# Attention output projection from rounded high and low parts

## The edit

The contexts are kept as a rounded high part (`mixed_hi`) and the remainder (`mixed_lo`), and the projection's weights as `w_out[:, c, 0]` and `w_out[:, c, 1]`. Per group of 128 rows one matmul multiplies the high contexts by both parts of the weights (384 columns) and a second the low contexts by the high weights (192 columns). ScalarE writes all high parts, VectorE all low parts and adds both halves of the result. The weights are loaded and split by GpSimd, ahead of its work on `w_mix`; the raw copy lies in staging space that `mix_raw` and `mixed_lo` use later, and two of the staging buffers for the QKV weights move to the place where `w_out` goes.

```diff
--- before.py
+++ after.py
@@ -250,7 +250,7 @@
         ps = lambda name, shape: ctx.enter_context(nc.psum_tensor(name, shape, F32))
         sem = lambda name: ctx.enter_context(nc.semaphore(f"attn_{name}"))
         w_q, w_k, w_v = keep["w_qkv"]
-        w_out_main, w_out_pairs = keep["w_proj"]
+        w_out = keep["w_proj"]
         b_qk = sb("b_qk", [P, 2 * QKV // P])
         b_v = sb("b_v", [P, QKV])
         b_proj = sb("b_proj", [P, D])
@@ -271,12 +271,23 @@
         pt = sb("pt", [P, 2, QUAD, P])
         v_flat = sb("v_flat", [P, QKV])
         v_rows = sb("v_rows", [P, UNIT, GROUPS, D])
-        mixed_rows = sb("mixed_rows", [P, KTILES, P])
+        mixed_hi = sb("mixed_hi", [P, KTILES, P], F32R)
         v_raw = v_rows[:, :, :, :].rearrange("p b g d -> p (b g d)")
         stage_base = aligned(nc.sbuf_base)
-        stage = [(sb(f"stage_main{i}", [P, QKV])[:, :], sb(f"stage_tail{i}", [TAIL, QKV])[:, :]) for i in range(2)]
+        sb("stage_space", [P, 2 * 3 * D + 3 * D])
+        mixed_lo = nc.alloc_sbuf_tensor_at("mixed_lo", [P, KTILES, P], F32R, offset=aligned(nc.sbuf_base))
+        sb("mixed_lo_space", [P, KTILES * P + 8])
+        assert 4 * KTILES * D <= nc.sbuf_base - stage_base
+        proj_raw = nc.alloc_sbuf_tensor_at("proj_raw", [P, KTILES, D], F32, offset=stage_base)
+        staged = lambda name, rows, at: nc.alloc_sbuf_tensor_at(name, [rows, QKV], F32, offset=at)[:, :]
+        stage = [(staged("stage_main0", P, keep["w_proj_base"]), staged("stage_tail0", TAIL, keep["w_proj_base"] + 4 * QKV)),
+                 (staged("stage_main1", P, keep["w_proj_base"] + 8 * QKV), staged("stage_tail1", TAIL, stage_base))]
         stage.append((v_raw[:, 0:QKV], v_raw[0:TAIL, QKV:2 * QKV]))
         neg_max = sb("neg_max", [P, QUADS, QUAD])
         sums = sb("sums", [P, QUADS, QUAD])
@@ -353,6 +364,8 @@
         inverse_ready = Signal(sem("inverse_ready"), QUADS)
         probs_ready = Signal(sem("probs_ready"), QUADS)
         mixed = Signal(sem("mixed"), QUADS, lent=QUADS)
+        mains_hi, tails_hi, half_added = Signal(sem("mains_hi"), QUADS), Signal(sem("tails_hi"), UNIT), Signal(sem("half_added"), UNIT)
+        proj_raw_loaded, proj_hi, proj_lo = (sem(f"proj_{n}") for n in ("raw_loaded", "hi", "lo"))
         mains_taken = Signal(sem("mains_taken"), QUADS, lent=1)
         tails_mixed = Signal(sem("tails_mixed"), UNIT, lent=UNIT)
         tails_taken = Signal(sem("tails_taken"), UNIT, lent=1)
@@ -436,8 +449,6 @@
             sp.wait_ge(token_rows[0], 16 * UNIT)
             load_weights(W_K)
             load_weights(W_Q)
-            for w, name in zip(keep["w_proj"], ("w_proj_main", "w_proj_tail")):
-                sp.dma_start(w[:, :, :], dram[name].rearrange("p (c n) -> p c n", n=D)).then_inc(keep["w_proj_loaded"], 16)
             move_v(0, -1, -1 - QK_SLOTS)
             for turn in range(UNITS):
                 Place.last = turn == UNITS - 1
@@ -479,7 +490,15 @@
             mix_hi, mix_lo, mix_stack = keep["w_mix"]
             pool.wait_ge(low_ready, 1)
-            pool.wait_ge(weights_lo[W_Q], VCUTS)
+            for w in (W_V, W_K, W_Q):
+                pool.wait_ge(weights_lo[w], VCUTS)
+            pool.dma_start(proj_raw[:, 0:CHUNKS, :], dram["w_proj_main"].rearrange("p (c n) -> p c n", n=D)).then_inc(proj_raw_loaded, 16)
+            pool.dma_start(proj_raw[:, CHUNKS:KTILES, :], dram["w_proj_tail"].rearrange("p (c n) -> p c n", n=D)).then_inc(proj_raw_loaded, 16)
+            pool.wait_ge(proj_raw_loaded, 32)
+            nc.gpsimd.tensor_scalar(w_out[:, :, 0, :], proj_raw[:, :, :], 1.0, 1.0, ALU.mult, ALU.mult).then_inc(proj_hi, 1)
+            pool.wait_ge(proj_hi, 1)
+            nc.gpsimd.tensor_tensor(w_out[:, :, 1, :], proj_raw[:, :, :], raw(w_out[:, :, 0, :]), ALU.subtract).then_inc(proj_lo, 1)
+            pool.wait_ge(proj_lo, 1)
             for part, (to, of) in enumerate(((slice(0, P), slice(0, MAIN)), (slice(0, TAIL), slice(MAIN, D)), (slice(TAIL, P), slice(MAIN, D)))):
                 pool.dma_start(mix_raw[to, min(part, 1), :], dram["w_mix"][of, :]).then_inc(mix_loaded, 16)
             pool.wait_ge(mix_loaded, 48)
@@ -504,7 +523,7 @@
             turns({"I": normalise, "H": weight_his})
-        out_of = lambda b: ps_scores[:, b, :, :].rearrange("p j k -> p (j k)")[:, 0:D]
+        out_of = lambda b: ps_scores[:, b, :, :].rearrange("p j k -> p (j k)")[:, 0:2 * D]
         pairs_of = lambda part: ps_pairs[part, :].rearrange("p (g k) -> p g k", g=GROUPS)
         @block.tensor
@@ -609,14 +628,14 @@
                 if part == 0:
                     pe.wait_ge(mains_taken.sem, mains_taken.at(turn, (b + 1) * (QUADS // UNIT) - 1))
                     if b == 0:
-                        pe.wait_ge(keep["w_proj_loaded"], 32)
+                        pe.wait_ge(proj_lo, 1)
                     pe.wait_ge(exps_ready.sem, exps_ready.at(turn, QUADS - UNIT + b))
                 if part == CHUNKS * OUTS // KTILES:
                     pe.wait_ge(tails_taken.sem, tails_taken.at(turn, b))
                 for c in range(part * KTILES // OUTS, (part + 1) * KTILES // OUTS):
-                    w = w_out_main[:, c] if c < CHUNKS else w_out_pairs[:, c - CHUNKS]
-                    last = nc.tensor.matmul(out_of(b), mixed_rows[:, c, :], w, start=c == 0, stop=c == KTILES - 1)
+                    nc.tensor.matmul(out_of(b), mixed_hi[:, c, :], w_out[:, c, :, :], start=c == 0, stop=False)
+                    last = nc.tensor.matmul(out_of(b)[:, 0:D], mixed_lo[:, c, :], w_out[:, c, 0, :], start=False, stop=c == KTILES - 1)
                 if part == OUTS - 1:
                     last.then_inc(out_filled.sem, 1)
@@ -630,9 +649,18 @@
             part = slice(0, P) if half is None else slice(half * TAIL, (half + 1) * TAIL)
             return ring[part, bank(slot), 0:UT].rearrange("p (g t) -> p g t", t=GROUP)
-        def by_group(kinds, at, groups):
+        def by_group(mixed_rows, kinds, at, groups):
             return mixed_rows[:, kinds, at:at + groups * GROUP].rearrange("p c (g t) -> p g c t", t=GROUP)
+        def mains_of(n, mixed_rows):
+            return by_group(mixed_rows, slice(0, CHUNKS), n % (QUADS // UNIT) * QUAD * GROUP, QUAD)
+        def tails_of(mixed_rows):
+            return by_group(mixed_rows, slice(CHUNKS, KTILES), 0, GROUPS)
+        from_mixed = lambda: ps_mixed[:, :, :].rearrange("p j (c t) -> p j c t", t=GROUP)
+        from_pairs = lambda: pairs_of(slice(0, P)).rearrange("p g (c t) -> p g c t", t=GROUP)
         @block.scalar
         def _(act):
@@ -680,7 +708,12 @@
                 if n % (QUADS // UNIT) == 0:
                     act.wait_ge(out_filled.sem, out_filled.at(turn, b - 1))
                 act.wait_ge(mixed.sem, mixed.at(turn, n))
-                nc.scalar.activation(by_group(slice(0, CHUNKS), n % (QUADS // UNIT) * QUAD * GROUP, QUAD), ps_mixed[:, :, :].rearrange("p j (c t) -> p j c t", t=GROUP), ACT.Copy).then_inc(mains_taken.sem, 1)
+                nc.scalar.activation(mains_of(n, mixed_hi), from_mixed(), ACT.Copy).then_inc(mains_hi.sem, 1)
+            def take_tails(turn, b, slot, hi, source):
+                act.wait_ge(out_filled.sem, out_filled.at(turn, b - 1))
+                act.wait_ge(tails_mixed.sem, tails_mixed.at(turn, b))
+                nc.scalar.activation(tails_of(mixed_hi), from_pairs(), ACT.Copy).then_inc(tails_hi.sem, 1)
             def mixer_his(turn, part, slot, hi, source):
                 act.wait_ge(ring_filled.sem, ring_filled.at(turn, slot))
@@ -698,7 +731,7 @@
                 act.dma_start(keep["norm"][row][:, :], dram[name].to_broadcast([P, D])).then_inc(keep["ln1_loaded"], 16)
             act.dma_start(keep["b_qk"][:, :], dram["b_mix_qk"]).then_inc(keep["b_qk_loaded"], 16)
             weight_his(W_K)
-            turns({"Y": mixer_his, "S": exps, "X": split_x, "T": turned_probs, "Q": take_qk, "R": take_mains, "W": lambda *_: weight_his(W_Q)})
+            turns({"Y": mixer_his, "S": exps, "X": split_x, "T": turned_probs, "Q": take_qk, "R": take_mains, "E": take_tails, "W": lambda *_: weight_his(W_Q)})
         @block.vector
         def _(dve):
@@ -809,10 +842,15 @@
                 dve.wait_ge(exps_ready.sem, exps_ready.at(turn, n))
                 nc.vector.reciprocal(inverse[:, n, :], sums[:, n, :]).then_inc(inverse_ready.sem, 1)
-            def take_tails(turn, b, slot, hi, source):
-                dve.wait_ge(out_filled.sem, out_filled.at(turn, b - 1))
-                dve.wait_ge(tails_mixed.sem, tails_mixed.at(turn, b))
-                nc.vector.tensor_copy(by_group(slice(CHUNKS, KTILES), 0, GROUPS), pairs_of(slice(0, P)).rearrange("p g (c t) -> p g c t", t=GROUP)).then_inc(tails_taken.sem, 1)
+            def mains_low(turn, n, slot, hi, source):
+                dve.wait_ge(mains_hi.sem, mains_hi.at(turn, n))
+                if (turn, n) == (0, 0):
+                    dve.wait_ge(proj_lo, 1)
```

(14 more changed lines are left out.)

## What the kernel has to compute

```python
_layernorm(x) = (x - mean) / sqrt(var + 1e-5)

# token and position embedding, then a layer norm            -> h    (16, 128, 192)
# attention, 8 heads of 192, softmax over the 128 keys of a sequence
qkv = x @ W_qkv + b_qkv                      # 192 -> 3 * 1536
energy = einsum('bhqd,bhkd->bhqk', q, k)
attn = softmax(energy) / sqrt(192)
out = einsum('bhal,bhlv->bhav', attn, v)     # the contexts
out = out.reshape(b, n, 8 * 192)
return out @ W_proj + b_proj                 # the output projection: 1536 -> 192

h = h + attention(_layernorm(h))
h = h + feed_forward(_layernorm(h))          # a second attention, an MLP, four experts
```

## Where the time went without the edit

| | before |
|---|---|
| median of 3 runs | 840.09 us (839.72 to 840.8) |
| the profiled execution | 838.52 us, span 836.8 us |
| PE, DVE, ACT, POOL busy | 93%, 63%, 57%, 31% |
| 36 to 76 us | PE busy 33.25 of 40.00, PEclk 0.91 |
| 76 to 410 us | PE busy 322.14 of 334.00, DVE 179.96, ACT 152.73, PEclk 1.00 |
| first scores, PE L572 x8 at 51.57 us | 2.05 us, idle before 3.52 |
| second scores, PE L572 x8 at 63.63 us | 1.06 us |
| `I0` on POOL at 59.79 us | 1.74 us, idle before 9.67 |
| PE L592 waiting for the copy L683, 76 to 410 us | 2.0 us in 2 times, at 394.27 (1.19) and 404.65 (0.78) |
| last projection, PE L619 | starts at 406.79 us |
| ACT copy L683, DVE copy L815, DVE subtract L1615 | mean 603, 692, 838 ns |

### One profiled run, no edit

How to read it: one execution, slowest core, us unless ns; L and a number is a source line. 1 busy time by engine, 2 the same in 40 slices (tenths; PEclk the granted TensorE clock), 3 DMA queues, 4 the chain that set the end, 5 groups by cost and what they waited for, 6 DMA issues and landing times.

```text
span 836.8 us, 16398 instructions
## 1 busy us (share of the span) xinstructions
PE 776.7 (93%) x5968; PEld 702.9 (84%) x5968; DVE 527.8 (63%) x1404; ACT 476.3 (57%) x1292; POOL 263.3 (31%) x479
## 2 busy tenths in 40 slices
PE   0779999999999999999789999999989999999998
PEld 0679989898989989898668888878888888888987
DVE  5964454446464554755689887764688676675665
ACT  2635363544435453544189789997446656655654
POOL 7322020201011020202257455556293070070160
PEclk9989999999999999999999999999999999999999
DMA  8813333331414233435310020000220000000000
GB/s 227 228 27 77 86 77 76 86 77 53 94 35 104 48 77 76 86 76 160 93 39 2 2 59 11 20 2 2 67 85 1 20 0 20 20 1 1 20 1 20
DMA packets 37504, 47.22 MB, mean 56 GB/s; under 512 B 4720, under 2 KB 32624, under 8 KB 37424
## 3 DMA queue, kind: packets, MB, share of 16 engines
q1 hardware_dynamic: 35040, 42.42, 20.7%
q0 software_dynamic: 944, 2.16, 1.0%
q10 hardware_dynamic: 1440, 1.59, 0.9%
HBM read 30.43 MB, written 15.73 MB: 55 GB/s over the span
## 4 chain that ended last, share of the span: by engine, by line
PE 39%; ACT 4%; DVE 4%; POOL 2%; issue 1%; DMA 1%; SPq 0%; DVEq 0%; ACTq 0%
PE mix_ring L1392 12%; PE mix_scores L1407 8%; PE mix_scores L1408 4%; PE mix_ring L1334 2%; ACT mix_probs L1442 2%; PE mix_ring L1279 2%; PE mix_ring L1346 2%; PE mix_scores L1268 1%; PE mix_ring L1240 1%; PE mix_ring L1305 1%; POOL mix_probs L1174 1%; PE mix_ring L1296 1%; PE mix_ring L1347 1%; DMA stage<-in_w 1%; PE mix_ring L1311 1%
## 5 line engine op out<-in xcount | busy, mean ns | idle before, releaser
L496 POOL TENSOR_SCALAR attn_probs<-attn_probs,attn_inverse 128x128 f32<-128x128 f32 x128 | 48.6, 380 | 299.3 <-DVE attn_inverse L810 291.6
L1615 DVE TENSOR_TENSOR mix_hid_lo<-mix_gelu,mix_hid_hi 128x512 fp32r<-128x512 f32 x96 | 80.3, 838 | 67.2 <-ACT mix_hid_hi L1495 66.4
L1407 PE MATMUL mix_scores<-mix_w,mix_hid_hi 128*128 128x384 f32 x384 | 115.9, 359 | 0.2
L1491 ACT ACTIVATE mix_gelu<-mix_ring,mix_b 128x512 f32<-128x512 f32 x96 | 65.7, 685 | 86.0 <-PE mix_ring L1392 79.9
L1408 PE MATMUL mix_scores<-mix_w,mix_hid_lo 128*128 128x192 f32 x384 | 96.5, 251 | 0.0
L1174 POOL TENSOR_SCALAR mix_probs<-mix_probs,mix_inverse 128x128 f32<-128x128 f32 x192 | 72.2, 399 | 57.0 <-DVE mix_inverse L1573 57.0
L669 ACT ACTIVATE attn_probs<-ps_scores,attn_neg_max 128x128 f32<-128x128 f32 x128 | 45.4, 366 | 73.5 <-DVE attn_neg_max L806 73.5
L1407 PEld LDWEIGHTS mix_scores<-mix_w,mix_hid_hi 128*128 128x128 f32 x384 | 72.2, 188 | 5.3 <-DVE mix_hid_lo L1615 0.8
L1408 PEld LDWEIGHTS mix_scores<-mix_w,mix_hid_lo 128*128 128x128 f32 x384 | 73.1, 190 | 3.3
L1442 ACT ACTIVATE mix_probs<-mix_scores,mix_neg_max 128x128 f32<-128x128 f32 x192 | 67.9, 395 | 1.9 <-DVE mix_neg_max L1565 1.8
L1208 POOL TENSOR_SCALAR bias_part<-mix_b,mix_gates 128x192 f32<-128x192 f32 x64 | 38.3, 616 | 93.9 <-DVE mix_gates L1651 92.7
(11 more groups left out here) (301 smaller groups left out, 2348.9 us busy)
## 6 DMA issues: line engine op xcount, KB each, us to landing
v_rows<-attn_v_flat SPq DMA_DIRECT2D x16, 768.0 KB, 3.8
attn_v_rows<-v_rows SPq DMA_DIRECT2D x128, 96.0 KB, 3.8
stage<-in_w SPq DMA_DIRECT2D x5, 576.0 KB, 6.0
stage<-in_w SPq DMA_DIRECT2D x10, 192.0 KB, 3.3
stage<-in_w SPq DMA_DIRECT2D x5, 384.0 KB, 4.4
attn_stage_main<-in_w_qkv SPq DMA_DIRECT2D x2, 768.0 KB, 11.5
h_rows<-hin SPq DMA_DIRECT2D x8, 192.0 KB, 2.0
mix_h<-h_rows SPq DMA_DIRECT2D x4, 384.0 KB, 3.3
```

Of the source, the lines that this page charges most:

```text
L496: last = nc.gpsimd.tensor_scalar(probs[:, n, j, :], probs[:, n, j, :], inverse[:, n, j:j + 1], float(D) ** -0.5, ALU.mult, ALU.mult)
L1407: nc.tensor.matmul(ps_out[:, b, 0:2 * D], hid_hi[:, i % 3, tile], w2[:, c, :, :], start=c == 0, stop=False)
L1491: nc.scalar.activation(gelu[:, i % 2, :], ring[:, bank("L1", i), :], ACT.Gelu, bias=b1[:, f * HC + c:f * HC + c + 1]).then_inc(chunk_read, 1)
L1615: nc.vector.tensor_tensor(hid_lo[:, i % 3, :], gelu[:, i % 2, :], raw(hid_hi[:, i % 3, :]), ALU.subtract).then_inc(lo_ready, 1)
```

## Measured

Run time went up by 0.56%.

The changed kernel took 843.61 us (median of 11 runs, 842.22 to 846.11) against 839.72 us before in the same comparison: a ratio of 1.0056, 95% interval 1.0043 to 1.0069, so 0.56% slower. The profiled execution of the changed kernel has a span of 841.9 us, that of before 836.8: the 5.1 us between them are taken apart here.

What follows compares the result with a forecast made beforehand. The prediction took TensorE to bound the attention stage. Its terms, -7.9 (saving) + 6 (start) + 3 (half clock) + 4 (last turn) + 1 (other turns), sum to +6 us, so 846 us, range 840 to 851.

Steps and rivals of the forecast that it cites:

- The saving: Attention stage's projection: 384 and 192 column pairs every 0.285 us against 0.326 in float32; 7.9 us less over 192 groups.
- The start: Start of the attention stage: GpSimd's weight set-up moves TensorE's first transposes from 63.17 to about 69 us, costing 6 us.
- Half clock behind the idle stretch: At the first scores: an idle stretch longer than 3.5 us again brings matmuls at half the clock, 3 us more.
- The last turn: Last attention turn: subtractions add 0.85 us twice, and the last projection's wait adds 2.3 us; together 4 us.
- The turns between: Other attention turns: VectorE's extra 33 us and the second residual add hide but for about 1 us.

## Review

### Why the prediction came out right, and where its steps did not

The forecast was 846 us, slower, between 840 and 851. The kernel went from 839.7 to 843.6 us, 0.56% slower. Direction and range held; two of the steps behind them did not, and one size was luck.

**The main cause.** The cheaper matmuls save what they should, and more than that is lost at the two ends of the attention stage, where TensorE has nothing else to do. With the set-up of the weights left out the time was 838.61 us; with the contexts' low parts left out 837.49; with both out 829.11, 10 us under the kernel before. So the two costs together, 14.5 us between the medians 843.61 and 829.11, outweigh the gain, and with either of them left the kernel stood about where it was before the change (839.45 us in that comparison). Singly they are worth 5.0 and 6.1 us, less than 14.5 together. In the profiled executions it is 6.0, 8.0 and 15.0; the executions of the single edits scatter over 6 to 9 us, and the rest is not taken apart.

**The saving, forecast at 7.9 us from the matmuls' spacing: confirmed.** A pair of 384 and 192 columns came every 0.283 us against 0.326 for a group in float32. With both costs out, the stretch from the first turn's transposes to the last turn's became 7.1 us shorter for 14 of 16 tiles. The further 3 us of that run are for the most part not the matmuls': the stage's end no longer hung on a chain of DMA issues behind VectorE's weight split (TensorE waited 1.77 us instead of 3.52), and behind it TensorE did not fall to half clock, as it had before the change.

**The start, forecast at 6 us: right in size by luck, wrong in its path.** The prediction let GpSimd come late by its own work, free at 67 us. It was free at 63.46 us: the load and split of `w_mix` took 9 us there instead of 12. By that path alone the transposes of the probabilities would have come at about 65.2 us (an estimate: 63.46 and the 1.74 us of the first normalisation), 2 us late and not 6. But the first transposes of the probabilities came at 68.74 us instead of 63.17, because VectorE was late. An add whose like took 0.56 us spanned 5.28 us beside GpSimd's 5.24 us subtraction. The copies of Q's tails out of PSUM come behind it, and so the first scores moved from 51.57 to 55.67 us; two norm steps, of 0.17 us otherwise, took 1.26 and 1.35 us beside the next subtractions. The kernel before shows the same on a smaller scale: this add and the multiplication ahead of it took 1.64 and 1.46 us beside two shorter subtractions of GpSimd, so the prediction could have read it there. With all subtractions cut into pieces the transposes of the normed input came at 60.49 us instead of 68.05.

The Trainium skill, "SBUF — State Buffer", section "SBUF: two separate sides", states that VectorE and GpSimd share a pair of ports as an exclusive lock: of a VectorE instruction with two SBUF inputs, as this add is, and a GpSimd instruction that reads SBUF, the one that starts first has it for its whole length, and the other waits. The traces agree: the add ended with the one long subtraction (5.28 us), after about one pass of several copies (2.34 us), and nearly at once beside short pieces (0.83 us).

Cutting did not make the kernel faster, though: 843.51 us with the long subtraction in 12 pieces, 844.54 with all of them cut. GpSimd's pieces took 7.1 us instead of 5.24, so TensorE then waited for GpSimd, until 66.95 and 67.30 us. What was still won at the start was lost again behind it: in the profiled execution with 12 pieces the first transposes came 1.8 us earlier, and the way from them to the last turn's projection took 1.7 us more, with TensorE at half clock behind them (granted clock 0.50) and once more in the last turn (0.55 over 3.4 us). Only leaving out the set-up brought the start back (63.70 us).

**Half clock behind the idle stretch, forecast at 3 us at the first scores: wrong in place and size.** There it cost nothing more. These matmuls ran at the lower of the two clocks before the change as well (2.05 us for eight, both times), and in the changed kernel 1.4 us less was lost, as the higher clock came back sooner. Half clock came at two other places. After the 3.83 us wait for the normed input, TensorE took 5.65 us instead of 4.04 from the first transposes of the probabilities to the next (granted clock 0.55): 1.6 us. And behind the longest wait of the last turn, 3.20 us, six groups of the second tile's projection came every 0.53 us instead of 0.283 (granted clock 0.50); that projection took 5.28 us, and 3.72 with the low parts left out, at the full clock: again 1.6 us, for which the prediction had no term. Of the start's forecast 3 us only the first 1.6 were there. In the profiled executions, 5.1 us apart where the forecast's terms add up to 6.1, this is the largest single difference.

**The last turn, forecast at 4 us: about right.** From its first transposes to the second tile's projection it took 24.09 us against 20.14, so 3.95 more. The subtractions took 0.69 us each, not 0.85, and the waits were longer for another reason. The longest, 3.20 us for the low parts, was not only two subtractions: ScalarE's copy of the tails was done at 409.71 us, and VectorE, busy with a weight split and the next stage's norm, began its subtraction at 410.86. Without low parts the turn took 4.6 us less up to the next stage, 1.6 of them from the clock. From the second tile's projection to the next stage the changed kernel took 0.7 us less than before: TensorE waited 1.71 us there instead of 3.52 and its matmuls were cheaper by 0.45, and half clock cost 1.6. The prediction had neither the shorter wait nor the clock.

**The turns between, forecast at 1 us for VectorE's added work: right.** With and without low parts, the set-up being out, they took 317.51 and 316.35 us: 1.2 us for 42 subtractions on an engine with room. The second residual add and the tails' copy on ScalarE were in both kernels and cost next to nothing, as the 7.1 us gained there are nearly the whole of the 7.2 that the matmuls should give.

### What to carry to other kernels

A stage that one engine bounds in its middle is bound by chains at its ends: price a saving per unit by the middle, and every added step by the first and last turn, where no other work covers it. Before work is put ahead of others on an engine that is 31% busy, look for who waits for that engine next and for who shares its memory ports: here a set-up that freed GpSimd 13 us later cost TensorE 5.6 us, by the estimate above more than half of it by way of VectorE. And when a cure for one late path lengthens the path beside it, the time says nothing about the cure; the experiment that takes both away is the one that prices them. Last, an idle stretch can cost its own length and a spell of half clock behind it: here 1.6 us behind a wait of 3.83 and 1.6 behind one of 3.20.

### What the runs showed of the hardware

The length of one GpSimd instruction, not the amount of its work, set how long a VectorE instruction beside it was held: 5.28 us, 2.34 us and 0.83 us for the same add beside one subtraction of 5.24 us, copies of about 2 us, and pieces of 0.59 us. Before the change, beside a subtraction of 1.71 us, it was 1.64 us. The instructions that copy Q's tails out of PSUM (64 partitions) were not held: beside GpSimd's pieces they took 0.89 us for two, as without them. Pieces have their price: 12 of 192 columns took 7.10 us where one of 2,304 took 5.24.
